# Moving the time mix's late LayerNorm additions, root, scaling and store to later chunks of the feed-forward

**Trace summary.** One profiled execution on the slowest core, in us unless ns is written; L12 is line 12 of the kernel. 1 busy time (PEld: TensorE's weight loads), 2 busy tenths in 40 slices (PEclk: granted clock), 3 DMA queues, 4 the chain that ended last, 5 costly groups with the idle time before them and its releaser, 6 DMA issues. The chain is left out here.

```text
span 1557.1 us, 22521 instructions
## 1 busy us (share of the span) xinstructions
PE 1472.2 (95%) x7681; PEld 1073.8 (69%) x7696; DVE 981.2 (63%) x1895; ACT 609.4 (39%) x1079; POOL 482.3 (31%) x393
## 2 busy tenths in 40 slices
PE   7999889999999999999999999999999899998787
PEld 5788768788888888888887764444444387774454
DVE  6888987845545554553333767777777485584554
ACT  4343355613412431341211134554555635323334
POOL 1233433303421440441342212222222263015663
PEclk9999999999999999999999989999999999999999
DMA  6022347404211420324257683566662665822226
GB/s 214 30 82 77 132 154 258 174 1 148 94 54 52 151 94 0 133 83 164 99 186 235 205 221 107 175 177 184 196 189 101 244 236 207 315 99 72 79 79 237
DMA packets 105230, 223.40 MB, mean 143 GB/s; under 512 B 9329, under 2 KB 35313, under 8 KB 104241
## 3 DMA queue, kind: packets, MB, share of 16 engines
q1 hardware_dynamic: 101392, 211.96, 40.6%
q0 software_dynamic: 3744, 10.23, 2.0%
HBM read 157.54 MB, written 64.36 MB: 143 GB/s over the span
## 5 line engine op out<-in xcount | busy, mean ns | idle before, releaser
L1995 ACT ACTIVATE at_pt<-at_st 128x512 f32<-128x512 f32 (+3 forms) x384 | 163.5, 497 | 145.1 <-PE at_st L2025 144.4
L958 POOL TENSOR_TENSOR ff_w_lo<-ff_raw,ff_w_hi 128x1024 fp32r<-128x1024 f32 x64 | 155.7, 2434 | 205.2 <-ACT ff_w_hi L988 205.2
L115 PE MATMUL op_bank<-ff_x_hi,ff_w_lo 128*128 128x512 f32 x512 | 199.4, 389 | 0.5 <-issue 0.5
L117 PE MATMUL op_bank<-ff_x_hi,ff_w_hi 128*128 128x512 f32 x512 | 199.3, 389 | 0.0
L116 PE MATMUL op_bank<-ff_x_lo,ff_w_hi 128*128 128x512 f32 x512 | 199.2, 389 | 0.0
L1225 DVE TENSOR_TENSOR ff_h_lo<-ff_hf,ff_h_hi 128x512 f32 (+1 forms) x64 | 148.2, 2315 | 53.6 <-ACT ff_h_hi L1113 53.3
L1370 DVE CUSTOM_DVE_ANT_0 mx_mx<-mx_mx,mx_mask 128x128 f32<-128x128 f32 (+2 forms) x200 | 101.7, 518 | 20.7 <-PE mx_mx L1358 19.9
L988 ACT ACTIVATE ff_w_hi<-ff_raw 128x1024 fp32r<-128x1024 f32 x64 | 67.8, 1061 | 118.2 <-PE op_bank L117 115.7
L2025 PE MATMUL at_st<-mx_qp,mx_kp 98*128 98x512 f32 (+3 forms) x288 | 102.2, 388 | 12.5 <-ACT at_pt L1995 9.4
L115 PEld LDWEIGHTS op_bank<-ff_x_hi,ff_w_lo 128*128 128x128 f32 x512 | 96.1, 188 | 21.1 <-issue 0.9
L117 PEld LDWEIGHTS op_bank<-ff_x_hi,ff_w_hi 128*128 128x128 f32 x512 | 96.1, 188 | 20.1
(11 more groups left out here) (465 smaller groups left out, 3355.2 us busy)
## 6 DMA issues: line engine op xcount, KB each, us to landing
ff_raw<-in_Wug SPq DMA_DIRECT2D x64, 512.0 KB, 3.4
at_raw<-in_expert_gu SPq DMA_DIRECT2D x16, 704.0 KB, 12.3
mx_qp<-q_hi SPq DMA_DIRECT2D x12, 512.0 KB, 6.2
mx_kp<-k_hi SPq DMA_DIRECT2D x12, 512.0 KB, 11.3
at_raw<-in_expert_d SPq DMA_DIRECT2D x8, 768.0 KB, 13.9
expert_gu_bf<-at_cast SPq DMA_DIRECT2D x16, 352.0 KB, 10.9
ex_e_gu<-expert_gu_bf SPq DMA_DIRECT2D x8, 704.0 KB, 8.2
tm_ln_res<-in_x SPq DMA_DIRECT2D x4, 1024.0 KB, 5.5
```

Source lines behind the costliest of these rows:

```text
L115: pe.matmul(out, cut_l(ll), cut_r(rh), start=first, stop=False, **kw)
L117: return pe.matmul(out, cut_l(lh), cut_r(rh), start=False, stop=last, **kw)
L958: pool.tensor_tensor(w[j][1][:, :, :, :], raw[:, j], f32(w[j][0][:, :, :, :]), ALU.subtract)\
L1995: act.activation(pt[:, s % PT, h, off:TB], st[(s * HG + h) % ST][:, off:TB], ACT.Exp, scale=SCALE).then_inc(exp_done, 1)
```

**Starting point.**

| what | before |
|---|---|
| median of 3 runs | 1564.48 us |
| profiled execution, its own time | 1558.8 us |
| its span | 1557.1 us |
| PE busy | 1472.2 us (95%) |
| DVE busy | 981.2 us (63%) |
| ACT busy | 609.4 us (39%) |
| POOL busy | 482.3 us (31%) |
| TensorE's granted clock, mean | 0.987 |

**Computes.**

```python
x = _layernorm(x + time_mix(x))           # "tm": the additions, root, scaling and store that are moved
# feed-forward ("ff")
x = fwht(x * SU_ug) / SCALE
x_up   = x @ W_up.T   * (Wscale_ug[:INTER] * SCALE)
x_gate = x @ W_gate.T * (Wscale_ug[INTER:] * SCALE)
x = silu(x_gate) * x_up
x = fwht(x * SU_dp) / SCALE
x = x @ W_down.T * (Wscale_dp * SCALE)
x = _layernorm(residual + x)
...       # attention and a mixture of experts follow
```

**Modification.** Chunks count from 0 in the code. The additions of tiles 2 and 3 (add, `bn_stats`, `bn_aggr`) go from the end of chunks 0 and 1 to chunks 6 and 7 on VectorE; the root goes from chunk 2 to chunk 8 on GpSimd; the four tiles' scaling on ScalarE goes from chunk 3 to chunks 9 and 10, two tiles each; the store, with its wait for the scaling, goes on SyncE from behind the load of chunk 7 to behind the load of chunk 12. The other scaling and store (block NB - 2) stay.

```diff
-    def scale_late(act, i):
-        for t in range(TT):
+    def scale_late(act, i, tiles):
+        for t in tiles:
             ln.scale_act(act, i, t)
...
             for n in range(4, NCH):
                 chunk(sp, 0, n - n % 2, n % 2)
-                if n in (4, 7):
+                if n in (4, 12):
                     tm.ln.store(sp, NB - 2 if n == 4 else NB - 1)
                 fold.store_after(sp, n)
                 fold.bring_back_after(sp, n)
...
-                    if folding(i) and n + j == 2:
+                    if folding(i) and n + j == 8:
                         tm.root_late(pool)
...
-                        if n + j in (0, 3):
-                            tm.scale_late(act, NB - 1 if n + j else NB - 2)
+                        if n + j == 0:
+                            tm.scale_late(act, NB - 2, range(TT))
+                        if n + j in (9, 10):
+                            tm.scale_late(act, NB - 1, range(2) if n + j == 9 else range(2, TT))
...
-                        if n + j < 2:
-                            tm.add_late(dve, 2 + n + j)
+                        if n + j in (6, 7):
+                            tm.add_late(dve, n + j - 4)
```

**Forecast.** The prediction took TensorE to bound the kernel, counting only what opens or closes its idle time in the feed-forward's first block. Its terms, -2.2 + 5.7 = about +3.5 us, gave 1568.0 us, range 1562 to 1572.

**After the run.** Run time stayed within half a per cent, up by 0.43%.

The changed kernel takes 1569.67 us (median of 24 runs, 1566.17 to 1574.8). The kernel before, run beside it on the same chips, takes 1562.71 us (24 runs, 1560.17 to 1571.37). The ratio is 1.0043, with a 95% interval of 1.0033 to 1.0054: slower by 5.2 to 8.4 us, about 6.7.

A forecast was written before the change was run, and what follows sets the result against it.

The forecast's parts named there:

- The gain: Feed-forward's first block, chunks 1 and 2: without the additions of tiles 2 and 3, TensorE waits less; 1.7 to 2.8 us gained.
- the one in chunk 2: TensorE's second wait, about 1 us, in chunk 2: between nothing and 1 us gained, as ScalarE's other scaling holds VectorE.
- VectorE had room for the additions in chunks 6 and 7: Chunks 6 and 7: VectorE has room for the additions moved there; no size given.
- The hold on the load: SyncE's store waits for scaling to about 278; chunk 13's load, issued at 278.9, lands near 285.4; ScalarE waits 6.3 us.
- The loss at TensorE: Behind ScalarE's wait for chunk 13's load, nearly all the delay reaches TensorE: 4 to 7 us, likeliest 5.7.
- The sum: Whole kernel: -2.2 + 5.7 = about +3.5 us, to 1568 us.
- the outcome given the best chance, within 0.3%: Whole kernel's time within 0.3% of before: chance 0.54, against 0.11 for faster and 0.35 for slower.

**Why the prediction was right in its chain, and short in its size.**

**The main cause.** The changed kernel is slower because SyncE, which issues everything in order, now waits for the late scaling ahead of the weight load of chunk 13. With all the late work kept and only the store (and its wait) put behind that load instead of ahead of it, the kernel took 1559.0 us against 1561.38 before, ratio 0.9982 (0.9969 to 0.9995), where the changed kernel has 1.0043 (1.0033 to 1.0054). So all of the loss hangs on this one place in SyncE's order, and the rest of the change is a gain of about 2.8 us (0.8 to 4.8 by the interval; 2.05 in the traces, at the end of the feed-forward).

**The gain: right.** The prediction gave 1.7 to 2.8 us for taking two additions off VectorE in chunks 0 and 1. TensorE's wait in chunk 1 fell from 3.25 to 1.56 us, that is by 1.69. For the one in chunk 2 it counted between nothing and 1 us, and nothing came (1.06 before, 1.11 after). Its reason, that ScalarE's scaling of the other block holds VectorE, fits the trace: ScalarE scales from 210.02 to 212.94, and VectorE, now free of the addition, stands still for 1.26 us until 213.55 for ScalarE's next result. No run moves that scaling, so this is not shown by a run. From the first product of the feed-forward (198.71 and 198.12 us) to that of chunk 11 on VectorE (279.28 and 276.81) the changed kernel needs 1.9 us less. The forecast that VectorE had room for the additions in chunks 6 and 7 holds: no wait of TensorE appears there.

**The hold on the load: right.** The prediction had SyncE reach the store, wait for the scaling until about 278, issue the load of chunk 13 at 278.9 and have it land 6.5 us later. Measured on the changed kernel: scaling done at 275.3 (by then the changed kernel is 2.5 us ahead), load issued at 276.41, its conversion at 283.31, 6.9 us later. ScalarE is ready for it when TensorE ends chunk 11, near 276.8, so the delay is 6.5 us, where 6.3 were forecast. Taking the two parts of it apart: with SyncE's wait kept but the megabyte issued behind the load, the kernel took 1565.23 us against 1561.38, ratio 1.0021 (1.0008 to 1.0035), and the stretch from VectorE's product of chunk 11 to that of chunk 15 was 31.96 us long, against 37.38 in the changed kernel and 26.02 before. With the store at the same place but its scaling done early, nothing to wait for, it was 26.07 us and the ratio 1.0005 (0.9992 to 1.0019). So neither the megabyte nor its place alone does harm that shows; the wait does, and once the load is late, the megabyte ahead of it adds 5.42 us to the stretch. How much the wait would cost with no store near it is not shown.

**The loss at TensorE: mis-sized.** This is the step that failed. The prediction passed the 6.3 us on to TensorE as 4 to 7 us, likeliest 5.7, and ended there; what the delay would do to the other engines and to the clock it put at nothing without a reason. The stretch from chunk 11 to chunk 15 grew by 11.36 us. Three things make it up:

- 6.33 us of TensorE's wait before the first tile of the pair of rows; this is the forecast term.
- 1.57 us more before the second tile. In the trace before VectorE's two low parts take 1.28 us together. In the changed kernel the held loads had landed together, and GpSimd's low part of chunk 14's weights, from 288.68 to 291.5, fell on VectorE's pair, which took 3.43 us (the second of the two 2.84 us instead of 0.68). With only SyncE's wait kept and the store behind the load, GpSimd's work began at 288.50, when the pair was all but done (287.34 to 288.62), and the pair took 1.28 us, with the DMA engines as busy (a share near 1.0 in both). The Trainium skill, "SBUF — State Buffer", section "Who interferes with whom", says that a VectorE instruction with two inputs in SBUF contends with a GpSimd instruction that reads SBUF; the traces agree, with 3.43 us beside GpSimd's work and 1.28 us without it.
- About 3.5 us, the rest of 11.36 less 7.90, for matmuls at half the clock: TensorE's granted clock stood at 0.50 (1.2 GHz) from 288 to 298 us, and its matmuls started 0.43 us apart instead of 0.23. With both waits filled with extra matmuls the clock stayed at 1.00 and the stretch was 2.50 us shorter, though TensorE had the same data to wait for. So filling gave back 2.5 of the 3.5 us. Of the rest about 0.5 was paid without loss, since slow matmuls ran into time that TensorE would have waited: the second wait is 2.06 us long where just the first is filled, and 1.57 here. The Trainium skill, "TensorE: Matmul & The Clock Gate", section "What's actually happening", has the clock set by how busy TensorE has been recently; the kernel with both waits filled agrees (1.00 in every microsecond from 281 to 303). This is one trace of each kernel.

**The sum.** -2.2 + 5.7 = +3.5 us was forecast; the interval of the ratio gives +5.2 to +8.4. In the traces the end of the feed-forward comes 9.00 us later (VectorE's first addition behind the last chunk, 729.97 us against 720.97), about 2 us of gain taken from 11.36 of loss. Of the 12.7 us between the two profiled spans the other 3.7 arise behind that, in the attention and the experts, which the change does not touch, and where the clock falls in both traces. That the medians differ by only 7 us while the traces have 9.00 at this mark is open; with both waits filled the mark is 6.49 us later than before, and the medians differ by 8.5. The clock falls at other places too and not in every execution, as at 192 us in the kernel that moves only the store, where it runs the same code as the kernel before, so that one trace of each kernel does not fix the clock's term.

The time of 1569.67 us lay in the range of 1562 to 1572, but the outcome given the best chance, within 0.3%, was not the one that came. That 1568.0 lies as near as 1.7 us is in part luck: it starts from 1564.48 us for the kernel before, which took 1562.71 when it ran beside the changed one. The loss itself was forecast at half its size (5.7 us against 11.36 in the traces).

**What to carry to other kernels.**

Work that moves later takes its store along, and a store's wait on an in-order issuing engine holds every load behind it: put the store behind the last load that is wanted before the store's data can be ready. Here one place further, behind the load of chunk 13, turned +6.7 us into -2.8. When a delay is passed down a chain of engines to TensorE, add to it what comes after the wait: here the held transfers landed together and made VectorE and GpSimd collide (1.57 us), and TensorE came back at half its clock (2.5 to 3.5 us).

**What the runs showed of the hardware.**

- Behind a wait of 6.33 us TensorE's clock stood at 0.50 for ten microseconds, at a cost of 2.5 to 3.5 us, and behind one of 4.64 us for three. Yet the kernel before waits 3.25 us at 211 us and its clock stays at 1.00 all along, while with 6.12 us of extra matmuls in the long wait and only 0.54 and 2.06 us left of waiting, the clock still fell to 0.50 for some six microseconds. The length of one wait did not foretell the fall in these traces. In the one trace in which TensorE had no wait here at all, the clock did not fall.
- VectorE's subtraction of two 128x512 operands took 0.67 us alone and 2.84 us beside GpSimd's work on the weights, in the changed kernel, with the same shape and within one microsecond of each other.
- The delay of a load did not go by the bytes ahead of it alone: the load of chunk 13 was converted 6.9 us after its issue with 1.5 MB ahead of it, and still 5.8 us after its issue with only 0.5 MB ahead and the 1 MB store 0.5 us behind it. The median load of these weights lands after 3.4 us. That the store behind it took the difference is likely and not shown.
